# Small scan model in a five-model kernel: depthwise taps joined to the input projection on TensorE, images in two pairs in two output halves

## The diff under test

The normalised, pooled input goes into a padded buffer l1_pad of 10x10 positions for each image, on 64 partitions by VectorE and, shifted left by one column, on the other 64 by ScalarE; for that the pooling matmuls are done twice. GpSimd multiplies the input projection's weights by the taps (l1_w), and TensorE does projection and taps as six matmuls (three of 128 rows with two taps each, three of 64 rows with one) for each of two pairs of images, the second pair on output partitions 32 to 63. The later steps keep the pairs on separate partitions or in separate PSUM banks: the activations and the gating work on 64 partitions by 128 columns in place of 32 by 256. The factor 0.5 of the SiLU is left out of scan_in and put into the scale of the next Tanh, into sc_delta and into bv_twice. The residual add is made in two halves.

```diff
@@ -69,23 +69,23 @@
...
-        l1_scale = sb("l1_scale", [C, B])
-        l1_shift = sb("l1_shift", [C, B])
-        l1_in = sb("l1_in", [C, B, NPOOL])
-        dw_pad = sb("dw_pad", [INNER, B * 10, 10])
-        dw_acc = sb("dw_acc", [INNER, B * 10, 8])
-        dw_half = sb("dw_half", [INNER, B * 10, 8])
-        dw_tanh = sb("dw_tanh", [INNER, B * 10, 8])
-        scan_in = sb("scan_in", [INNER, B * 10, 8])
+        l1_scale = sb("l1_scale", [P, B])
+        l1_shift = sb("l1_shift", [P, B])
+        l1_pad = sb("l1_pad", [P, B, 10, 10])
+        l1_w = sb("l1_w", [P, 6, INNER])
+        HALF_POOL = 2 * NPOOL
+        dw_tanh = sb("dw_tanh", [2 * INNER, HALF_POOL])
+        scan_in = sb("scan_in", [2 * INNER, HALF_POOL])
+        bv_twice = sb("bv_twice", [P, 1])
         bd_half = sb("bd_half", [P, 1])
         sc_tanh = sb("sc_tanh", [P, B * NPOOL])
         sc_delta = sb("sc_delta", [P, B * NPOOL])
         sc_keep = sb("sc_keep", [P, B * NPOOL])
         sc_add = sb("sc_add", [P, B * NPOOL])
         sc_state = sb("sc_state", [P, B * NPOOL])
-        gate_tanh = sb("gate_tanh", [INNER, B * NPOOL])
-        gated = sb("gated", [INNER, B * NPOOL])
-        up_in = sb("up_in", [NPOOL, B * C])
+        gate_tanh = sb("gate_tanh", [2 * INNER, HALF_POOL])
+        gated = sb("gated", [2 * INNER, HALF_POOL])
+        up_in = sb("up_in", [P, 2 * C])
         x2 = sb("x2", [P, T, C])
@@ -264,7 +264,7 @@
...
             pool.memset(xn_pad, 0.0).then_inc(sem("cleared"), 1)
-            pool.memset(dw_pad[:], 0.0).then_inc(sem("cleared"), 1)
+            pool.memset(l1_pad[:], 0.0).then_inc(sem("cleared"), 1)
...
@@ -281,6 +281,9 @@
...
+            pool.wait_ge(sem("loaded_g1"), 16)
+            pool.tensor_tensor(l1_w[:], cst("l1_w_in")[:, 0:INNER].unsqueeze(1).to_broadcast([P, 6, INNER]),
+                               cst("l1_w_taps").rearrange("p (k o) -> p k o", k=6), ALU.mult).then_inc(sem("l1_w"), 1)
             pool.memset(m_in[:], 0.0).then_inc(sem("cleared"), 1)
...
@@ -441,20 +444,25 @@
             act.wait_ge(sem("l1_var"), 1)
             act.activation(l1_sd[:], l1_var[:], ACT.Sqrt, bias=cst("eps")).then_inc(sem("l1_sd"), 1)
             act.wait_ge(sem("cleared"), 2)
+            act.wait_ge(sem("pool_psum"), 1)
+            act.wait_ge(sem("l1_shift"), 1)
+            for b in range(B):
+                act.activation(l1_pad[C:P, b, 1:9, 0:8],
+                               PA[C:P, 512 + b * NPOOL:512 + (b + 1) * NPOOL].rearrange("p (i j) -> p i j", i=HP),
+                               ACT.Identity, scale=l1_scale[C:P, b:b + 1], bias=l1_shift[C:P, b:b + 1])\
+                   .then_inc(sem("l1_high"), 1)
+
             act.wait_ge(sem("l1_y_psum"), 1)
-            act.activation(dw_pad[:].rearrange("p (b i) j -> p b i j", b=B)[:, :, 1:9, 1:9],
-                           PB[0:INNER, 0:256].rearrange("p (b i j) -> p b i j", b=B, i=HP), ACT.Copy)\
-               .then_inc(sem("dw_pad"), 1)
-
-            act.wait_ge(sem("dw_acc"), 1)
-            act.activation(dw_tanh[:, 0:38], dw_acc[:, 0:38], ACT.Tanh, scale=0.5).then_inc(sem("dw_tanh"), 1)
+            act.activation(dw_tanh[:], PB[0:2 * INNER, 0:HALF_POOL], ACT.Tanh, scale=0.5).then_inc(sem("dw_tanh"), 1)
             act.wait_ge(sem("l1_gate_psum"), 1)
-            act.activation(gate_tanh[:], PB[0:INNER, 512:768], ACT.Tanh, scale=0.5).then_inc(sem("gate_tanh"), 1)
+            act.activation(gate_tanh[:], PB[0:2 * INNER, 512:512 + HALF_POOL], ACT.Tanh, scale=0.5).then_inc(sem("gate_tanh"), 1)
             act.wait_ge(sem("delta_psum"), 1)
             act.wait_ge(sem("bd_half"), 1)
-            act.activation(sc_tanh[:], PC[:, 0:256], ACT.Tanh, scale=0.5, bias=bd_half[:]).then_inc(sem("sc_tanh"), 1)
+            act.activation(sc_tanh[:].rearrange("p (a n) -> p a n", a=2),
+                           PC[:, :].rearrange("p (a n) -> p a n", a=2)[:, :, 0:HALF_POOL], ACT.Tanh, scale=0.25, bias=bd_half[:])\
+               .then_inc(sem("sc_tanh"), 1)
             act.wait_ge(sem("up_in_psum"), 1)
-            act.activation(up_in[:], PD[0:NPOOL, 512:768], ACT.Copy).then_inc(sem("up_in"), 1)
+            act.activation(up_in[:], PC[:, 0:2 * C], ACT.Copy).then_inc(sem("up_in"), 1)
...
@@ -685,54 +693,47 @@
...
-            then(dve.reciprocal(l1_scale[:], l1_sd[0:C]))
-            then(dve.tensor_scalar(l1_scale[:], l1_scale[:], cst("l1_gn_w", 0, C), None, ALU.mult))
-            then(dve.tensor_tensor(l1_shift[:], tot[0:C, :, 0], l1_scale[:], ALU.mult))
-            then(dve.tensor_scalar(l1_shift[:], l1_shift[:], -1.0, cst("l1_gn_b", 0, C), ALU.mult, ALU.add))
+            then(dve.reciprocal(l1_scale[:], l1_sd[:]))
+            then(dve.tensor_scalar(l1_scale[:], l1_scale[:], cst("l1_gn_w"), None, ALU.mult))
+            then(dve.tensor_tensor(l1_shift[:], tot[:, :, 0], l1_scale[:], ALU.mult))
+            dve.tensor_scalar(l1_shift[:], l1_shift[:], -1.0, cst("l1_gn_b"), ALU.mult, ALU.add).then_inc(sem("l1_shift"), 1)
+            dve.wait_ge(sem("l1_shift"), 1)
+            dve.wait_ge(sem("cleared"), 2)
             dve.wait_ge(sem("pool_psum"), 1)
             for b in range(B):
-                dve.tensor_scalar(l1_in[:, b], PA[0:C, 512 + b * NPOOL:512 + (b + 1) * NPOOL],
-                                  l1_scale[:, b:b + 1], l1_shift[:, b:b + 1], ALU.mult, ALU.add)\
-                   .then_inc(sem("l1_in"), 1)
+                dve.tensor_scalar(l1_pad[0:C, b, 1:9, 1:9],
+                                  PA[0:C, 512 + b * NPOOL:512 + (b + 1) * NPOOL].rearrange("p (i j) -> p i j", i=HP),
+                                  l1_scale[0:C, b:b + 1], l1_shift[0:C, b:b + 1], ALU.mult, ALU.add)\
+                   .then_inc(sem("l1_low"), 1)
+            dve.tensor_scalar(bv_twice[:], cst("l1_bv"), 2.0, None, ALU.mult).then_inc(sem("bd_half"), 1)
             dve.tensor_scalar(bd_half[:], cst("l1_bd"), 0.5, None, ALU.mult).then_inc(sem("bd_half"), 1)
-            dve.wait_ge(sem("dw_pad"), 1)
-            for k in range(9):
-                src = dw_pad[:, k // 3:k // 3 + 38, k % 3:k % 3 + 8]
-                wk = cst("l1_w_dw", 0, INNER)[:, k:k + 1]
-                if k == 0:
-                    then(dve.tensor_scalar(dw_acc[:, 0:38], src, wk, None, ALU.mult))
-                elif k < 8:
-                    then(dve.scalar_tensor_tensor(dw_acc[:, 0:38], src, wk, dw_acc[:, 0:38], ALU.mult, ALU.add))
-                else:
-                    dve.scalar_tensor_tensor(dw_acc[:, 0:38], src, wk, dw_acc[:, 0:38], ALU.mult, ALU.add)\
-                       .then_inc(sem("dw_acc"), 1)
-            dve.wait_ge(sem("dw_acc"), 1)
-            then(dve.tensor_scalar(dw_half[:, 0:38], dw_acc[:, 0:38], 0.5, None, ALU.mult))
             dve.wait_ge(sem("dw_tanh"), 1)
-            dve.scalar_tensor_tensor(scan_in[:, 0:38], dw_tanh[:, 0:38], 1.0, dw_half[:, 0:38], ALU.add, ALU.mult)\
+            dve.scalar_tensor_tensor(scan_in[:], dw_tanh[:], 1.0, PB[0:2 * INNER, 0:HALF_POOL], ALU.add, ALU.mult)\
                .then_inc(sem("scan_in"), 1)
             dve.wait_ge(sem("sc_tanh"), 1)
             dve.tensor_scalar(sc_keep[:], sc_tanh[:], -0.5, 0.5, ALU.mult, ALU.add).then_inc(sem("sc_keep"), 1)
-            then(dve.tensor_scalar(sc_delta[:], sc_tanh[:], 0.5, 0.5, ALU.mult, ALU.add))
+            then(dve.tensor_scalar(sc_delta[:], sc_tanh[:], 0.25, 0.25, ALU.mult, ALU.add))
             dve.wait_ge(sem("sc_keep"), 1)
             dve.memset(sc_keep[:].rearrange("p (n l) -> p n l", l=HP)[:, :, 0:1], 0.0).then_inc(sem("sc_keep"), 1)
             dve.wait_ge(sem("value_psum"), 1)
-            then(dve.scalar_tensor_tensor(sc_add[:], PC[:, 512:768], cst("l1_bv"), sc_delta[:], ALU.add, ALU.mult))
+            dve.wait_ge(sem("bd_half"), 2)
+            then(dve.scalar_tensor_tensor(sc_add[:].rearrange("p (a n) -> p a n", a=2),
+                                          PD[:, :].rearrange("p (a n) -> p a n", a=2)[:, :, 0:HALF_POOL], bv_twice[:],
+                                          sc_delta[:].rearrange("p (a n) -> p a n", a=2), ALU.add, ALU.mult))
             dve.wait_ge(sem("sc_keep"), 2)
             dve.tensor_tensor_scan(sc_state[:], sc_keep[:], sc_add[:], 0.0, ALU.mult, ALU.add)\
                .then_inc(sem("sc_state"), 1)
             dve.wait_ge(sem("scan_mean_psum"), 1)
             dve.wait_ge(sem("gate_tanh"), 1)
-            dve.scalar_tensor_tensor(gated[:], gate_tanh[:], 1.0, PD[0:INNER, 0:256], ALU.add, ALU.mult)\
+            dve.scalar_tensor_tensor(gated[:], gate_tanh[:], 1.0, PB[0:2 * INNER, 0:HALF_POOL], ALU.add, ALU.mult)\
                .then_inc(sem("gated"), 1)
             dve.wait_ge(sem("up_psum"), 1)
-            dve.tensor_tensor(x2[:].rearrange("p (b h) c -> p h b c", h=2),
-                              x1[:].rearrange("p (b h) c -> p h b c", h=2),
-                              PA[:, 0:512].rearrange("p (h b c) -> p h b c", h=2, b=B), ALU.add).then_inc(sem("x2"), 1)
-            dve.wait_ge(sem("x2"), 1)
```

(80 more changed lines are left out.)

## The computation

```python
y = (x - mu) * lax.rsqrt(var + EPS)              # mean and variance of each image
y = y * gn_w[None, :, None, None] + gn_b[None, :, None, None]
y = y.reshape(B, C, h, DS, w, DS).mean(axis=(3, 5))
y = jnp.einsum('oc,bchw->bohw', w_in, y)
y, gate = (y[:, :INNER], y[:, INNER:])
y = lax.conv_general_dilated(y, w_dw, (1, 1), 'SAME', feature_group_count=INNER, ...)
y = jax.nn.silu(y)
rows = _bidir(y by rows, row_wd, row_bd, row_wv, row_bv)   # 0.5 * (forward + backward)
cols = _bidir(y by columns, col_wd, col_bd, col_wv, col_bv)
y = 0.5 * (rows + cols)
y = y * jax.nn.sigmoid(gate)
y = jnp.einsum('oc,bchw->bohw', w_out, y)
y = jax.image.resize(y, (B, C, H, W), method='bilinear')
return residual + y

# one direction of _bidir: delta = sigmoid(wd @ s + bd), value = wv @ s + bv,
# state = (1 - delta) * state + delta * value
```

## Where the time went without the edit

| what | value |
|---|---|
| time, median of 3 runs | 526.09 us (525.41 to 526.39) |
| profiled execution: its time, its span | 527.04 us, 525.3 us |
| TensorE matmul busy | 388.0 us (74%) |
| VectorE busy | 342.2 us (65%) |
| ScalarE busy | 167.5 us (32%) |
| GpSimd busy | 199.5 us (38%) |
| mean granted TensorE clock | 0.782 |

### Profiler output for the unedited kernel

One profiled execution on the slowest core, in us unless ns is written; L12 is line 12 of the kernel. 1 busy time (PEld: TensorE's weight loads), 2 busy tenths in 40 slices (PEclk: granted clock), 3 DMA queues, 4 the chain that ended last, 5 costly groups with the idle time before them and its releaser, 6 DMA issues.

```text
span 525.3 us, 4976 instructions
## 1 busy us (share of the span) xinstructions
PE 388.0 (74%) x1590; PEld 206.0 (39%) x1590; DVE 342.2 (65%) x702; ACT 167.5 (32%) x251; POOL 199.5 (38%) x166
## 2 busy tenths in 40 slices
PE   3989974479387876878767996468798393856994
PEld 1358851233032332323245442154555172344442
DVE  3174535356899999999854269565456788574356
ACT  2266422038655555356301001211443100501000
POOL 4085940315366666466626002531344402230000
PEclk9979995577569999799975998555569577555998
DMA  8400000000000000000000000000000000000000
GB/s 350 181 1 1 2 2 0 0 0 2 0 0 0 0 0 0 0 0 0 0 2 0 0 1 0 1 0 0 2 0 2 0 1 1 0 0 1 0 1 20
DMA packets 1460, 7.50 MB, mean 14 GB/s; under 512 B 288, under 2 KB 672, under 8 KB 928
## 3 DMA queue, kind: packets, MB, share of 16 engines
q1 hardware_dynamic: 1440, 7.24, 3.5%
HBM read 6.98 MB, written 0.26 MB: 14 GB/s over the span
## 4 chain that ended last, share of the span: by engine, by line
PE 26%; DVE 21%; issue 7%; POOL 4%; ACT 2%; DVEq 0%; POOLq 0%; PEldq 0%
PE psum_a L1392 3%; PE psum_b L1392 3%; POOL ln_r L249 2%; DVE room L1055 2%; PE psum_d L1424 2%; DVE ln_out L762 2%; DVE ln_stats L742 2%; PE psum_a L1339 2%; DVE ln_aff L932 1%; PE psum_c L1470 1%; DVE psum_a L815 1%; DVE psum_d L815 1%; PE psum_d L1359 1%; PE psum_d L1408 1%; PE psum_c L1408 1%
## 5 line engine op out<-in xcount | busy, mean ns | idle before, releaser
L352 POOL TENSOR_TENSOR room<-room 128x1024 f32<-128x1024 f32 x32 | 75.4, 2355 | 45.7 <-DVE room L823 40.2
L1296 PE MATMUL psum_b<-room,pack_g 128*128 128x512 f32 x128 | 63.3, 620 | 5.8 <-POOL room L352 3.1
L242 POOL TENSOR_SCALAR ln_ve<-ln_mv 128x4 f32<-128x4 f32 x24 | 6.2, 259 | 146.5 <-DVE ln_mv L745 146.4
L505 ACT ACTIVATE room<-psum_c 128x1024 f32<-128x1024 f32 x32 | 32.7, 1023 | 54.8 <-PE psum_c L1289 54.7
L1339 PE MATMUL psum_a<-pack_g,ln_out 128*64 128x128 f32 (+1 forms) x48 | 13.7, 428 | 38.6 <-DVE ln_out L762 38.6
L823 DVE TENSOR_TENSOR_SCAN room<-room,psum_a 128x1024 f32<-128x1024 f32 x16 | 36.6, 2287 | 4.0 <-DVE psum_a L815 2.7
L823 DVE TENSOR_TENSOR_SCAN room<-room,psum_d 128x1024 f32<-128x1024 f32 x16 | 36.6, 2287 | 3.0 <-DVE psum_d L815 2.9
L1296 PEld LDWEIGHTS psum_b<-room,pack_g 128*128 128x128 f32 x128 | 25.2, 199 | 29.4 <-issue 16.9
L508 ACT ACTIVATE room<-room,m_a 128x1020 f32<-128x1020 f32 x32 | 36.4, 1136 | 0.0
L281 POOL TENSOR_TENSOR room<-room 128x768 f32<-128x768 f32 x8 | 22.6, 2838 | 20.7 <-ACT room L420 14.2
L249 POOL TENSOR_TENSOR ln_r<-ln_ve,pack_g 128x4 f32<-128x4 f32 (+1 forms) x24 | 27.8, 1159 | 2.0
(11 more groups left out here) (326 smaller groups left out, 837.0 us busy)
## 6 DMA issues: line engine op xcount, KB each, us to landing
pack_gc<-in_gc SPq DMA_DIRECT2D x1, 1593.0 KB, 13.7
pack_gm<-in_gm SPq DMA_DIRECT2D x1, 1196.0 KB, 10.3
pack_gm<-in_gm SPq DMA_DIRECT2D x1, 1192.0 KB, 16.0
pack_g<-in_g SPq DMA_DIRECT2D x1, 1113.5 KB, 6.0
pack_g<-in_g SPq DMA_DIRECT2D x1, 851.0 KB, 8.0
pack_gx<-in_gx SPq DMA_DIRECT2D x1, 640.5 KB, 3.6
out<-room SPq DMA_DIRECT2D x2, 128.0 KB, 2.4
pack_low<-in_low SPq DMA_DIRECT2D x1, 224.0 KB, 7.9
```

Of the source, the lines that this page charges most:

```text
L352: pool.tensor_tensor(m_hc[:, k % 2], m_h[:, k % 2], m_cs[k], ALU.mult).then_inc(sem("m_hc"), 1)
L505: act.activation(m_cs[k], PC[:, :], ACT.Copy).then_inc(sem("m_cs"), 1)
L1296: last = pe.matmul(PB[:, h * 512:(h + 1) * 512], ident, m_hc[:, slot, h * 512:(h + 1) * 512], start=first, stop=last_one, skip_group_check ...
```

## A guess before measuring

In the scan stage almost every operation waits for the one before, so shorter operations save time directly. Removed work gave -6.5 us, additions (+0.8, +0.2, +0.1) left net -5.4: 520.7 us, range 518.6 to 523.4.

## Measured

Change in run time: -1.5%.

The changed kernel takes 517.48 us (median of 4 runs, 516.83 to 518.49), the kernel before beside it 525.75 us (median of 4). The ratio is 0.985, with a 95% interval of 0.983 to 0.9871: the changed kernel is faster by 8.3 us, by 6.8 to 8.9 at the bounds. The profiled execution took 516.83 us, with a span of 515.0 us.

The account below looks back on a forecast made before the run.

Parts of the forecast that it names:

- the main mechanism: Scan stage, TensorE: the two output halves counted as overlapping, so twelve tap passes of 0.213 us take 2.6 us.
- Taps: Path from l1_in ready to scan_in written: 7.5 us falls to 3.7 with 12 matmuls replacing projection and VectorE taps, 3.8 saved.
- Scan mean, gating, output projection: Behind the taps: scan mean 3.7 to about 2.0 us (-1.7), gated and up_in -0.25, output projection saves 0.4.
- Pooling: Start of the scan stage: pooling matmuls double from 1.12 us and stand ahead of the image sums on TensorE, +0.8 us.
- TensorE sits at half its clock in the stage: Scan stage: granted TensorE clock said to be 0.50 from 86 to 98 us.
- Resize: Late in the scan stage: halves share the output columns, so it saves perhaps 0.3 of 2.07 us.
- Delta and value products: Scan stage, between taps and scan mean: they stay as they are, a difference of 0.
- Evictions and residual add: Added work in the scan stage: four ScalarE evictions beside VectorE's four, +0.2 us; x2 in two adds, +0.1.
- What follows "shifts as a block": Everything behind the scan stage: it moves earlier unchanged, adding nothing to the net -5.4 us.
- The strongest way to the other side: Scan stage: halves don't overlap, taps 5.1 us, mean 3.4; a lower clock behind eats the 1 us saving: 526.8 us.

## Looking back

### Why the prediction was too cautious

The prediction was 520.7 us, with a range from 518.6 to 523.4 us, from 526.09. The measured time is 517.48 us, 3.2 below it and 1.1 below the range. The direction was right, and so was the main mechanism, that the passes of the two halves overlap on TensorE. Of the 3.2 us, 1.8 come from terms of the sum (the pooling, which was charged 0.8 us that it did not cost, the resize and the delta product, which were given too little). Another 1.1 lie outside the stage, where the prediction let everything shift as a block, and 0.3 are the kernel before, which measured 525.75 us beside the changed one. The stage's 7.15 us alone would have given 518.9 us, just inside the range, which begins at 518.6; that the time lies outside it hangs on the parts outside the stage as well.

**The main cause of the gain.** The stage of the small scan model became 7.15 us shorter, 24.38 to 17.23 us, because its products behind the image sums are split into two halves whose passes run side by side on TensorE while the vector and scalar operations between them work on 64 partitions and half the columns. With the split alone and the nine taps left on VectorE the stage was 5.8 us shorter; moving the taps to TensorE on top of it brought 1.3. These are stages of one profiled execution each; by the medians the split alone took 520.49 us against 525.0, 4.5 us less. Moving the taps to TensorE without splitting took 524.9 us against 525.0 of the kernel before, and its stage was 1.8 us shorter. That the passes must run side by side is shown by the order: with the same matmuls issued all of one half and then all of the other, the kernel took 521.26 us in place of 517.48, and the taps took 5.75 us in place of 2.96.

**Taps: right in size.** The path from the ready input to scan_in was to shrink by 3.8 us; up to the start of the delta product it shrank by 3.9. With the taps left on VectorE and only the halves, this path shrank by 2.2 (7.52 to 5.34 us), so more than half of the 3.9 us needs no move to TensorE.

**Scan mean, gating, output projection: right.** Forecast -1.7 and -0.65, measured -1.75 and -0.6.

**Pooling: wrong, by 0.8 us.** The prediction charged 0.8 us because the pooling matmuls double and stand ahead of the image sums. They write partitions 0 to 63 and 64 to 127 in turn, and the pairs overlapped: 32 passes took 1.13 us where 16 had taken 1.12, and the sums started 1.08 us after the pooling, as before. The same reasoning that the prediction used for the taps was not used here. With all of one half ahead of the other the 32 passes took 1.84 us, and most of the charge would have been real. The prediction also said that TensorE sits at half its clock in the stage; the pooling runs at full clock in both kernels, and the lower level begins at about 78 us.

**Resize: wrong, by 0.5 us.** It was given 0.3 us because its halves share the output columns. They stand on different input rows and write different PSUM banks, and they overlapped: 2.07 to 1.23 us.

**Delta and value products: wrong, by 0.3 us.** "They stay", said the prediction. Their passes now have 128 columns and stand on eight places (four output groups by two input groups) where they had 256 columns on four, and they took less: from the first pass to the ScalarE operation behind it 0.78 us in place of 1.21.

**Evictions and residual add:** +0.4 where +0.2 was forecast, and -0.1 where +0.1 was. Together the terms make the 1.8 us between the forecast 5.4 and the measured 7.15.

**What follows "shifts as a block": not quite.** The medians differ by 8.3 us, 1.1 more than the stage. The bounds of the ratio (6.8 to 8.9 us) hold 7.15, so this may be spread. There is a candidate: in the attention stage, 280 us later and unchanged, the granted clock rose from 0.50 to 1.00 one round earlier in the changed kernel's trace, and the distance between the two traces grew there by 3.1 us. With a delay of 7.84 us put into the changed kernel the kernel took 9.3 us more (526.82 less 517.48) and its trace had the late rise; with one of 3.90 us it took 4.3 more and its trace had the early rise. Over seven kernels with one trace each, the four with the late rise took 425.9 to 427.0 us from the end of the stage to the end of the program, the three with the early one 423.9 to 424.4. That the change moved the rise is not shown, as executions of the kernel before differ among themselves (524.0 to 526.8 us). How much of the 1.1 us comes from it stays open.

**The strongest way to the other side** was that the halves don't overlap, and 526.8 us. Pulled apart by the order of issue, they cost 3.8 us, and even that kernel stood 0.8% below the one before. It is not the full test of that case, since its scan mean still overlapped in part (2.83 us, not 3.4) and the clock rose behind it, which shortened the resize to 0.72 us.

The Trainium skill says in "TensorEngine Tiling (Array Packing)", section "Key Properties", that different tiles can execute their weight loads and matmuls in parallel; the scan mean's 3.73 to 1.97 us agrees. The same page, in "Gotcha 1: PSUM Pressure", has different row tiles write to different PSUM banks, and here the halves of the resize do (2.07 to 1.23 us); no run here puts them in one bank.

### What to carry to other kernels

Where a float32 matmul uses 32 or 64 output partitions, it is worth trying to split its columns into halves on separate output groups and to issue the halves alternately: at the same granted clock (0.50) the scan mean here took 1.97 us alternately, 2.83 us in turn and 3.73 us unsplit. The layout pays again in vector and scalar operations that follow it (seven taps on VectorE went from 3.87 to 2.74 us), and a copy of a small product on the other 64 partitions can be free if it alternates with the first. Don't credit moving work to TensorE before trying the new layout on the old engine: here the layout alone had 5.8 of the stage's 7.15 us.

### What the runs showed of the hardware that was not expected

- Order matters (the taps took 2.96 us alternately and 5.75 in turn), and nearby matmuls of different output groups are not started strictly in program order. With the halves in turn, the gate's first half (which stands behind all the taps in the program) has a pass that starts at 84.63 us, while passes of the second half's taps, which stand before it, start at 84.84 us and later. "TensorE: Matmul & The Clock Gate" of the Trainium skill, section "The mechanism", has matmuls start and end in strict order; for these two output groups the records of this run differ.
- Thirty-two float32 pooling passes of 32 columns on alternating 64-partition groups took 1.13 us, sixteen on one group 1.12 us, both at a granted clock of 1.00.
- The clock can come back inside the stage: with the halves in turn, behind taps of 5.75 us and a scan mean of 2.83, the granted clock rose to a mean of 0.98 and the resize took 0.72 us in place of 1.23; with the taps on TensorE and no halves it rose under the taps (0.75 from 82.5 to 84.8 us). In the other five traces it stayed at 0.50 from the projection or the taps to the end of the stage. That the added TensorE work brought the clock back is likely, and not shown.
- A higher clock does not shorten every product. With the taps on TensorE and no halves, the delta product ran at a granted clock of 1.00 and the operation behind it started 1.18 us after its first pass; in the kernel before, at 0.50, it was 1.21 us. Its passes stand on four output groups.
- The place of a clock rise far behind an edit is worth a look before the edit is credited with the whole difference: two delays of the same kernel, 3.90 and 7.84 us, had the rise in different rounds of the attention loop, 280 us later. One trace of each can't tell the shift from what differs between executions.
